# Transposing x for 16 tiles of a shared MLP on VectorE instead of TensorE, with its loads in quarters

## The chip, the cores and the metric

One core of one Trainium2 chip runs the whole program. The metric is the device time of one execution in microseconds (us), as the median of several runs. A profile is one execution of its own, taken by the hardware profiler; its time is given beside its span.

## What is computed

x has 4096 rows (32 tiles of 128) of 512 numbers. A first layer adds, for each row, the two best of 8 experts and a shared MLP; a second layer sends its result through the two best of 8 plain matrices; the sum with x is the output. All in float32.

```python
def _moe_forward(hidden_states, g, wt, wg, w_gate, w_up, w_down, sw_gate, sw_up, sw_down):
    ...
    gp = _leaky(jnp.einsum('th,ehm->etm', x, w_gate))
    up = jnp.einsum('th,ehm->etm', x, w_up)
    y_all = jnp.einsum('etm,emh->eth', gp * up, w_down)
    y_sel = y_all[topk_idx, jnp.arange(T)[:, None], :]
    y = (y_sel * topk_w[..., None]).sum(1).reshape(b, s, h)
    p = _leaky(hidden_states @ sw_gate) * (hidden_states @ sw_up) @ sw_down
    y = y + p
    ...
def _L0_ffn_ref(inputs, Wg, We, be):
    ...
    y = jnp.einsum('bsd,eod->bseo', inputs, We) + be
    return jnp.einsum('bseo,bse->bso', y, cw)
x = x + _L0_ffn_ref(_L0_cond_ref(x, cond_64, ...), ...)
```

## The kernel before

There is no scheduler: each engine runs a program written out by hand, in that order, and semaphores are the only ties between engines. A product in float32 is three passes over a high and a low part (`PASSES`), so each operand has a `hi` copy (ScalarE) and a `lo` remainder (VectorE).

The stages, with their place in the profile:

- to 183 us: loads, router scores, and the shared MLP of tiles 0 to 15, in blocks of 4 tiles (`UNITS`);
- 183 to 536 us, the slots: 71 slots (`NS`) of 128 gathered rows go through their expert. `cond_step` on each engine is one slot. Its rows are loaded in four quarters by SP (`load_slot`) and transposed by one VectorE instruction (`turn_rows`, L1919), a block transpose of 32x32 pieces, for which the expert weights lie in memory order `(p k)`;
- 527 to 753 us, the middle: tiles 16 to 31 (`HALF` to `NT`-1) go through the shared MLP, one per step (`mid_step`, then the loop over `MID_ROUTE` to `MID_END`), while the first layer's results are gathered and combined. "Step j" below is the step that multiplies tile j. In steps 17 to 24 two combined tiles of the first half (`combine`, numbers c = 0 to 15) go beside tile j; from step 20 (on VectorE from 19) also the tile's own combination (`combine_own`) with a lag of 3 (`OWN_LAG`). Steps 25 to 33 also split the second layer's matrices in quarters (`turn_we` on TensorE, `we_high` on ScalarE, `we_low` on VectorE, three quarters q0, q1, q2 a step) and route the second layer's first half (`route(1, ...)`, one part a step);
- from 753 us: the second layer, its two halves, and the output.

The names that the change touches, all in the middle:

- `s_turn(j, b)` on TensorE (L975 in the profile, tile name `ps_xT<-ident,rows`): four 128x128 transposes of the rows of tile j into the bank `ps_xT`. It stands at the start of step j-1, ahead of `s_gate_up(j-1, b, 0)`. `s_turn(16)` stands after the matrices of slot 69 have been started and before `turn_hidden(70)`.
- `s_rows_hi` (ScalarE, L1372 `rows_T<-ps_xT`) and `s_rows_lo` (VectorE, L1859) read that bank and make the two copies for `s_gate_up` (TensorE, L1060 `ps_gu<-sh_w,rows_T`). ScalarE goes on with `s_leaks`, VectorE with `s_hidden`; `s_gate_up(j, b, 0)` waits until `s_hidden(j-1)` is done.
- `load_x`: SP loads tiles 16 and 17 after the slots' transposes are done (`turned[0]` at `NS`), between its stores of slots 67 and 68; ScalarE's queue issues the loads of tiles 18 to 31, that of tile j+3 behind `s_rows_hi(j+1)` in step j. One DMA of 256 KB each.
- `turn_y`, `copy_y`, `score_y`: a combined tile is transposed by TensorE (L975 `ps_yT<-ident,c_y`), copied by ScalarE (L1372 `y_T<-ps_yT`) and multiplied by the second router (L1197). `turn_own` and `score_own` do it for own tiles.
- in steps 25 to 33 `own()`, in the middle of the second `s_gate_up`, waits until `we_low(q0)` of the same step is done, since both use the bank `ps_yT`:

```python
                def own():

                    pe.wait_ge(we_lo, min((j - MID_ROUTE) * WE_STEP + 1, WE_BESIDE * KC))
                    turn_own(n, j - OWN_LAG - 1)
```

- `load_shared`, `load_shared_part`: loads of the shared weights for the middle, in `(k p)` order.

Of the kernel before, what the change touches and what calls it, by code (L numbers as in the profile page):

```python
# [34 lines left out]
P = 128  # L35
# [7 lines left out]
def moe_kernel(nc, x, cond, wt, wg, w_gate, w_up, w_down, sw_gate, sw_up, sw_down, Wg, We, be, out):  # L43
    B, S, D = x.shape
# [54 lines left out]
    with ExitStack() as ctx:  # L99
# [471 lines left out]
        def _(sp):  # L571
# [18 lines left out]
            def load_x(j, b, first=False):  # L590
                if not first:
                    sp.wait_ge(s_turned, j - 1 - KEPT)
                sp.dma_start(rows[:, b, :], xf[bass.ds(j * P, P), :]).then_inc(s_x_loaded[b], 16)
# [70 lines left out]
            def load_shared_part(n, k):  # L664
                w = (sw_gate, sw_up, sw_down)[n]
                sp.dma_start(sh_raw[:, n * KC + k, :], w[k * P:(k + 1) * P, :]).then_inc(shared_loaded[n], 16)
# [9 lines left out]
            load_shared([0])  # L676
# [4 lines left out]
            for j in range(HALF, HALF + 2):  # L681
                load_x(j, j % 2, first=True)
            for s in range(NS - 3, NS):
                cond_step(s, s % 2)

# [286 lines left out]
        def _(pe):  # L972
# [94 lines left out]
            def s_turn(j, b, first=False):  # L1067
                pe.wait_ge(s_x_loaded[b], turns(j - KEPT, b))
                if not first:
                    pe.wait_ge(s_hi, j - KEPT)  # L1070
                    pe.wait_ge(s_lo, j - KEPT)
                turn(ps_xT, rows[:, b, :]).then_inc(s_turned, 1)

# [107 lines left out]
            for s in range(NS - 1, NS + 2):  # L1181
                if s < NS:
                    gate_up(s, s % 2)
                if s == NS:
                    pe.wait_ge(hi_done[0], NS)
                    pe.wait_ge(lo_done[0], NS)
                    s_turn(HALF, 0, first=True)
                if s - 1 < NS:
                    turn_hidden(s - 1)
                down(s - 2, s % 2)  # L1190
# [49 lines left out]
            def mid_step(j, b, n, first=False, down=True, own=True, first_down=False):  # L1240

                c = (j - HALF) * 2 - 2
                s_turn(j + 1, 1 - b)
# [18 lines left out]
            s_turn(HALF + 1, 1)  # L1262
# [107 lines left out]
        def _(act):  # L1370
# [152 lines left out]
            for s in range(NS - 1, NS + 2):  # L1523
                if s < NS:
                    leak_slots(s, s % 2)
                if s - 1 < NS:
                    hidden_T(s - 1)
                if s == NS - 1:
                    act.wait_ge(gu_done, NS)
                    split_shared(1, [0])  # L1530
                if s == NS:
                    s_rows_hi(HALF, 0)
                    load_x(HALF + 2, 0)
                if s == NS + 1:
                    split_shared(1, [1])
                result(s - 2, s % 2)
# [29 lines left out]
            load_x(HALF + 3, 1)  # L1566
# [63 lines left out]
        def _(dve):  # L1630
# [319 lines left out]
            run(dve, cond_step, 2, NS - 1, 2)  # L1950
            hidden(NS - 1, (NS - 1) % 2)
# [45 lines left out]
            def mid_step(j, b, n, own=True, first_own=False, turned_own=1):  # L1997
# [26 lines left out]
            s_hidden_lo(sh[1], j - 1)  # L2024
            for j in range(MID_ROUTE, MID_END):
# [122 lines left out]
```

## Time and profile before

| | |
|---|---|
| median of 3 runs (range) | 1062.27 us (1061.59 to 1063.29) |
| the profiled execution: time, span, mean granted clock | 1061.34 us, 1059.5 us, 0.978 |
| TensorE (PE) busy, share of the span | 993.9 us, 94% |
| VectorE (DVE) | 618.6 us, 58% |
| ScalarE (ACT) | 311.1 us, 29% |
| GpSimd (POOL) | 327.2 us, 31% |
| the 64 transposes of x in the middle, TensorE | 10.1 us busy, 282 ns mean |
| the 71 block transposes of slots, VectorE | 78.6 us busy, 1107 ns mean |

Matmuls overlap each other, so their mean durations don't add up; how long a group holds TensorE is read from the starts of what stands before and behind it in the timeline. Times of the profile count from the span's start.

### The profile page before, as it was taken

The page shows a single profiled execution, that of the slowest core. Times are in us where ns is not written, and L with a number is a line of the kernel's source. Part 1 is how long each engine was busy: PE and PEld are TensorE (multiplying, and loading weights), DVE is VectorE, ACT ScalarE, POOL GpSimd, SP SyncE. Part 2 cuts the span into 40 slices and gives each one's busy share as a digit, 9 for nine tenths or more (in the row PEclk, how much of TensorE's full clock was granted, in tenths as well). Part 3 has the DMA queues.
Part 4 walks back from the last instruction along what each step waited for, and adds up shares of the span by engine and source line. Part 5 has one row for each costly group of instructions (what it writes and reads, how often), then busy time and mean ns, then how long its engine had stood idle before and what let it go on. Part 6 is the DMA issues. An engine that isn't in the chain of part 4 may idle for free.

```text
span 1059.5 us, 17782 instructions
## 1 busy us (share of the span) xinstructions
PE 993.9 (94%) x4720; PEld 765.1 (72%) x4721; DVE 618.6 (58%) x1017; ACT 311.1 (29%) x588; POOL 327.2 (31%) x378
## 2 busy tenths in 40 slices
PE   7999999799999999999989999999899999999940
PEld 6788888566666666666668888888778888778830
DVE  5778653755555555555465555776656544556637
ACT  4412224433333333333342222332411111111100
POOL 0000023333333333100046431112365556565510
PEclk9999999899999999999999999999999999999985
DMA  9711256889878778633468774444744466889799
GB/s 321 253 62 42 80 167 228 267 266 264 256 240 240 250 240 250 205 116 106 144 202 294 235 254 138 140 120 140 247 155 155 150 199 213 307 304 318 227 328 374
DMA packets 143559, 225.10 MB, mean 212 GB/s; under 512 B 14856, under 2 KB 75784, under 8 KB 143384
## 3 DMA queue, kind: packets, MB, share of 16 engines
q1 hardware_dynamic: 112496, 123.77, 35.2%
q0 software_dynamic: 28944, 97.01, 28.7%
q10 hardware_dynamic: 2072, 3.71, 1.2%
q8 instruction: 27, 0.44, 0.2%
q14 instruction: 20, 0.16, 0.1%
HBM read 145.79 MB, written 78.64 MB: 212 GB/s over the span
## 4 chain that ended last, share of the span: by engine, by line
PE 87%; DMA 6%; DVE 3%; issue 2%; ACT 1%; POOL 1%; ACTq 0%; SPq 0%; DVEq 0%; POOLq 0%
PE ps_gu L1060 34%; PE ps_o L1060 22%; PE ps_o L1157 11%; PE ps_hT L975 2%; DMA last_z<-z_rows 2%; PE ps_gu L975 2%; PE ps_o L1108 2%; PE ps_xT L975 2%; PE ps_yT L975 2%; PE ps_o L1007 1%; PE ps_r L1197 1%; PE ps_r L1035 1%; PE ps_yT L1108 1%; PE ps_hT L1108 1%; DMA bias<-in_L_ffn_be 1%
## 5 line engine op out<-in xcount | busy, mean ns | idle before, releaser
L1060 PE MATMUL ps_o<-ffn_w,rows_T 128*128 x936 | 237.5, 403 | 4.3 <-issue 2.2
L1060 PE MATMUL ps_gu<-gu_w,rows_T 128*128 x852 | 239.4, 430 | 1.8 <-DVE rows_T L1859 1.3
L1060 PEld LDWEIGHTS ps_gu<-gu_w,rows_T 128*128 128x128 f32 x852 | 161.7, 190 | 68.0 <-issue 35.1
L1060 PEld LDWEIGHTS ps_o<-ffn_w,rows_T 128*128 128x128 f32 x936 | 170.6, 189 | 42.3 <-issue 6.9
L853 POOL DMA_INDIRECT gather_ring<-in_x,idx x71 | 71.9, 1013 | 292.0 <-DMA x_slots<-gather_ring 178.7
L1157 PE MATMUL ps_o<-down_w,hid_T 128*128 x284 | 133.9, 594 | 1.1 <-ACT hid_T L1372 0.6
L1859 DVE TENSOR_TENSOR rows_T<-ps_xT,rows_T 128x512 fp32r<-128x512 f32 x126 | 86.9, 689 | 73.7 <-ACT rows_T L1372 73.2
L1372 ACT ACTIVATE rows_T<-ps_xT 128x512 fp32r<-128x512 f32 x126 | 76.0, 603 | 112.9 <-PE ps_xT L975 105.7
L1060 PE MATMUL ps_gu<-sh_w,rows_T 128*128 128x512 f32 x384 | 99.4, 406 | 0.6 <-DVE s_hid L1875 0.5
L1060 PE MATMUL ps_gu<-x_T,sh_w 128*128 128x512 f32 x384 | 91.1, 391 | 0.0
L853 POOL DMA_INDIRECT slot_rows<-y_rows,idx x78 | 77.6, 995 | 32.4 <-issue 24.2
L1060 PEld LDWEIGHTS ps_gu<-x_T,sh_w 128*128 128x128 f32 x384 | 71.6, 188 | 15.0
L1919 DVE STREAM_TRANSPOSE ps_xT<-rows 128x512 f32<-128x512 f32 x71 | 78.6, 1107 | 6.5 <-DMA rows<-x_slots 2.7
L1060 PEld LDWEIGHTS ps_gu<-sh_w,rows_T 128*128 128x128 f32 x384 | 70.0, 190 | 15.5 <-issue 1.2
L1925 DVE TENSOR_TENSOR leak<-leak,ps_gu 128x256 f32<-128x256 f32 x71 | 29.9, 421 | 78.2 <-ACT leak L1477 78.2
L1157 PEld LDWEIGHTS ps_o<-down_w,hid_T 128*128 128x128 f32 x284 | 48.4, 190 | 36.3 <-issue 36.3
L874 POOL COPY cols<-pos 128x2 uint32 (+1 forms) x16 | 3.0, 186 | 195.5 <-DMA cond_slots<-res 100.4
L1372 ACT ACTIVATE hid_T<-ps_hT 128x256 f32<-128x256 f32 x71 | 27.4, 386 | 110.8 <-PE ps_o L1157 110.4
L1477 ACT ACTIVATE leak<-ps_gu 128x256 f32<-128x256 f32 x71 | 27.3, 384 | 99.6 <-PE ps_gu L1060 97.1
L2053 DVE TENSOR_TENSOR res<-ps_o,bias 128x512 f32<-128x512 f32 x40 | 27.6, 691 | 46.4 <-PE ps_o L1060 40.8
L1372 ACT ACTIVATE rows_T<-ps_gu 128x512 fp32r<-128x512 f32 x39 | 23.4, 600 | 105.0 <-PE ps_gu L975 105.0
L956 POOL DMA_INDIRECT z_rows<-res,z_index x40 | 39.5, 988 | 46.9 <-DVE res L2053 45.3
(202 smaller groups left out, 1319.8 us busy)
## 6 DMA issues: line engine op xcount, KB each, us to landing
rows<-x_slots SPq DMA_DIRECT2D x284, 64.0 KB
cond_slots<-res SPq DMA_DIRECT2D x71, 256.0 KB
x_slots<-gather_ring POOLq DMA_DIRECT2D x35, 512.0 KB, 5.6
we_raw<-in_L_ffn_We SPq DMA_DIRECT2D x32, 256.0 KB, 4.2
fin_z<-z_rows SPq DMA_DIRECT2D x16, 512.0 KB, 7.1
last_z<-z_rows SPq DMA_DIRECT2D x16, 512.0 KB, 7.5
x_in<-in_x SPq DMA_DIRECT2D x7, 1024.0 KB, 7.7
y_rows<-c_y SPq DMA_DIRECT2D x17, 256.0 KB, 3.3
```

What stands on the lines that cost most here:

```text
L853: nc.gpsimd.indirect_dma_start(out=dst, out_offset=None, in_=src, in_offset=bass.IndirectOffsetOnAxis(ap=column, axis=0)).then_inc(done, 16)
L956: nc.gpsimd.indirect_dma_start(out=z_rows[n - 1], out_offset=bass.IndirectOffsetOnAxis(ap=z_index[n][:, s:s + 1], axis=0), in_=z_bank[g % ...
L975: ins = pe.transpose(dst[:, c * P:(c + 1) * P], src[:, c * P:(c + 1) * P], ident[:, :])
L1060: ins = pe.matmul(dst, lhs(l, c), rhs(r, c), start=n == 0, stop=n == len(steps) - 1)
L1108: ins = pe.matmul(ps_p[t], rows_T[:, u % 2, l, t, :], sh_w[:, 2, r, m, :], start=m + n == 0, stop=m == KC - 1 and n == len(PASSES) - 1)
L1157: ins = pe.matmul(ps_o[b], hid_T[:, 0, c, :], down_w[:, bass.ds(e, 1), c, :].rearrange("p a n -> p (a n)"), start=c == 0, stop=c == MC - 1)
L1372: return nc.scalar.activation(dst, src, ACT.Copy)
L1477: nc.scalar.activation(leak[:, :], ps_gu[b][:, 0:M], ACT.Copy, scale=LEAKY_SLOPE).then_inc(leak_done, 1)
L1859: return tt(buf[:, 1, :, :].rearrange("p c n -> p (c n)"), bank, buf[:, 0, :, :].rearrange("p c n -> p (c n)").bitcast(F32), ALU.subtract)
L1919: nc.vector.transpose(ps_xT.rearrange("p (c g i) -> p c g i", c=KC, g=P // QUARTER), rows[:, b, :].rearrange("p (g j c) -> p c g j", g=P / ...
L1925: tt(leak[:, :], leak[:, :], ps_gu[b][:, 0:M], ALU.max).then_inc(max_done, 1)
L2053: tt(z_bank[place], ps_o[pair(n, b)], bias[:, bass.ds(e, 1), :].rearrange("p a n -> p (a n)"), ALU.add).then_inc(res_ready[n], 1)
```

## The change

The transposes of x for tiles 16 to 31 leave TensorE. VectorE does them with the block transpose of the slots: tile 16 ahead of `hidden(70)`, tile 17 behind `s_rows_lo(16)`, tile 18 behind the first two `combine`, and tile j+2 as the last instruction of step j from then on. Each load of a tile of x becomes four DMAs of 64 KB in 512-byte pieces (`load_quarters`), and SP also issues the loads of tiles 18 and 19. The shared gate and up weights are loaded in `(p k)` order, which the block transpose needs.

```diff
+        def load_quarters(eng, dst, src, done):
+
+            src = src.rearrange("(g i) (a f) -> a i g f", g=P // QUARTER, f=P)
+            for a in range(D // P):
+                eng.dma_start(dst[a * QUARTER:(a + 1) * QUARTER, :].rearrange("p (g f) -> p g f", f=P),
+                              src[a]).then_inc(done, 16)
...
             sp.wait_ge(turned[0], NS)
             for j in range(HALF, HALF + 2):
-                load_x(j, j % 2, first=True)
+                load_x(j, j % 2)
             for s in range(NS - 3, NS):
                 cond_step(s, s % 2)
+                if s > NS - 3:
+                    j = HALF + 2 + s - (NS - 2)
+                    sp.wait_ge(s_turned, j - 1 - KEPT)
+                    load_x(j, j % 2)
...
                 if s == NS:
-                    pe.wait_ge(hi_done[0], NS)
-                    pe.wait_ge(lo_done[0], NS)
-                    s_turn(HALF, 0, first=True)
...
             def mid_step(j, b, n, first=False, down=True, own=True, first_down=False):
                 c = (j - HALF) * 2 - 2
-                s_turn(j + 1, 1 - b)
                 s_gate_up(j, b, 0)
...
             def load_x(j, b):
-                act.dma_start(rows[:, b, :], xf[bass.ds(j * P, P), :]).then_inc(s_x_loaded[b], 16)
+                load_quarters(act, rows[:, b, :], xf[bass.ds(j * P, P), :], s_x_loaded[b])
...
             run(dve, cond_step, 2, NS - 1, 2)
+            def s_turn(j, b, first=False):
+                dve.wait_ge(s_x_loaded[b], turns(j - KEPT, b, each=16 * (D // P)))
+                if first:
+                    dve.wait_ge(hi_done[0], NS)
+                    dve.wait_ge(lo_done[0], NS)
+                else:
+                    dve.wait_ge(s_hi, j - KEPT)
+                    dve.wait_ge(s_lo, j - KEPT)
+                nc.vector.transpose(ps_xT.rearrange("p (c g i) -> p c g i", c=KC, g=P // QUARTER),
+                                    rows[:, b, :].rearrange("p (g j c) -> p c g j", g=P // QUARTER, c=KC)
+                                    ).then_inc(s_turned, 1)
+
+            s_turn(HALF, 0, first=True)
             hidden(NS - 1, (NS - 1) % 2)
...
                 combine((j - HALF) * 2 + 1, 1, n + 2)
+                s_turn(j + 2, b)
...
             s_rows_lo(HALF, 0)
+            s_turn(HALF + 1, 1)
             split_shared(1, [1])
...
             for c in range(2):
                 combine(c, c, first=True)
+            s_turn(HALF + 2, 0)
```

In the order of instructions the change shows at three places. A row's L number is a line of its own file, so the same line has another number in the two.

VectorE where the slots end and the middle begins; `leak` and `hid` are slot 70's. Before:

```order
L1925 TENSOR_TENSOR leak<-leak,ps_gu 128x256 [waits leak_done]
L1929 TENSOR_TENSOR hid<-leak,ps_gu 128x256 [waits hid_turned,max_done]
L1661 TENSOR_TENSOR sh_w<-sh_raw,sh_w 128x2048 [waits sw_hi]
L1859 TENSOR_TENSOR rows_T<-ps_xT,rows_T 128x512 [waits s_hi]
L1661 TENSOR_TENSOR sh_w<-sh_raw,sh_w 128x2048 [waits sw_hi]
L1859 TENSOR_TENSOR rows_T<-ps_xT,rows_T 128x512 [waits s_hi]
```

With the change:

```order
L1951 STREAM_TRANSPOSE ps_xT<-rows 128x512 [waits lo_done0,hi_done0,s_x_loaded0]
L1917 TENSOR_TENSOR leak<-leak,ps_gu 128x256 [waits leak_done]
L1921 TENSOR_TENSOR hid<-leak,ps_gu 128x256 [waits hid_turned,max_done]
L1653 TENSOR_TENSOR sh_w<-sh_raw,sh_w 128x2048 [waits sw_hi]
L1851 TENSOR_TENSOR rows_T<-ps_xT,rows_T 128x512 [waits s_hi]
L1951 STREAM_TRANSPOSE ps_xT<-rows 128x512 [waits s_lo,s_hi,s_x_loaded1]
L1653 TENSOR_TENSOR sh_w<-sh_raw,sh_w 128x2048 [waits sw_hi]
L1851 TENSOR_TENSOR rows_T<-ps_xT,rows_T 128x512 [waits s_hi]
```

Slot 70's two operations now stand behind an instruction that waits for a load of x.

VectorE from `combine(1)` on, into step 17 (`c_p`, `c_y` are the two halves of a `combine`). Before:

```order
L1958 SCALAR_TENSOR_TENSOR c_p<-c_y_103,share_63,c_p 128x512 [waits c_gathered1,c_p_loaded1]
L1964 SCALAR_TENSOR_TENSOR c_y<-c_y_103,share_63,c_p 128x512 [waits c_half]
L1859 TENSOR_TENSOR rows_T<-ps_xT,rows_T 128x512 [waits s_hi]
L1870 TENSOR_TENSOR s_leak_96<-s_leak_96,ps_gu 128x512 [waits s_leak_done]
L1875 TENSOR_TENSOR s_hid_97<-s_leak_96,ps_gu 128x512 [waits s_hid_turned,s_gu_done,s_max_done]
```

With the change:

```order
L1963 SCALAR_TENSOR_TENSOR c_p<-c_y_103,share_63,c_p 128x512 [waits c_gathered1,c_p_loaded1]
L1969 SCALAR_TENSOR_TENSOR c_y<-c_y_103,share_63,c_p 128x512 [waits c_half]
L1951 STREAM_TRANSPOSE ps_xT<-rows 128x512 [waits s_lo,s_hi,s_x_loaded0]
L1851 TENSOR_TENSOR rows_T<-ps_xT,rows_T 128x512 [waits s_hi]
L1862 TENSOR_TENSOR s_leak_96<-s_leak_96,ps_gu 128x512 [waits s_leak_done]
L1867 TENSOR_TENSOR s_hid_97<-s_leak_96,ps_gu 128x512 [waits s_hid_turned,s_gu_done,s_max_done]
```

The transpose of tile 18 stands behind `combine(1)`, which waits for its gathers.

ScalarE in step 17, the same in every later step up to 28 (`s_turned` is raised by the transpose). Before:

```order
L1372 ACTIVATE rows_T<-ps_xT 128x512 [waits s_gu_done,s_turned]
L1464 DMA rows<-in_x 128x512
L1414 ACTIVATE s_leak_96<-ps_gu 128x512 [waits s_hid_done,s_gu_done]
L1372 ACTIVATE y_T<-ps_yT 128x512 [waits y_turned]
L1372 ACTIVATE s_hid_T_98<-ps_hT 128x512 [waits s_p_done,s_hid_turned]
```

With the change:

```order
L1367 ACTIVATE rows_T<-ps_xT 128x512 [waits s_gu_done,s_turned]
L550 DMA rows<-in_x 32x4x128 x4
L1409 ACTIVATE s_leak_96<-ps_gu 128x512 [waits s_hid_done,s_gu_done]
L1367 ACTIVATE y_T<-ps_yT 128x512 [waits y_turned]
L1367 ACTIVATE s_hid_T_98<-ps_hT 128x512 [waits s_p_done,s_hid_turned]
```

ScalarE's order stays, but the engine that raises `s_turned` is another, and four issues stand where one stood.

## Rows read from the trace of the kernel before

**Rows 1.** The page, part 4: the chain that ended last, by engine.
```profile
PE 87%; DMA 6%; DVE 3%; issue 2%; ACT 1%; POOL 1%; ACTq 0%; SPq 0%; DVEq 0%; POOLq 0%
```

**Rows 2.** Busy time by stretch: PE, PEld, DVE, ACT, POOL (instructions), clock, DMA share, GB/s.
```profile
580.00:600.00 20.00, 19.90 (x124) 17.20 (x123) 9.35 (x14) 5.08 (x10) 10.04 (x14) 1.00 0.76 248
680.00:700.00 20.00, 19.76 (x112) 16.24 (x111) 15.33 (x39) 7.83 (x15) 2.37 (x4) 1.00 0.48 145
```

**Rows 3.** Timeline of PE, start of step 21: start, length, line, operation.
```profile
590.85 0.60 PE L975 MATMUL ps_xT<-ident,rows 128*128 128x128 f32 x4
591.20 3.04 PE L1060 MATMUL ps_gu<-sh_w,rows_T 128*128 128x512 f32 x12
```

**Rows 4.** Tile rows, 500 to 560 us: ns min/median/max of each line; landing in us.
```profile
L613 SPq DMA_DIRECT2D rows<-x_slots x12: 317/400/449, 502.8 to 513.3; - x12
L1919 DVE STREAM_TRANSPOSE ps_xT<-rows x5: 1093/1094/1121, 500.3 to 519.3; 128x512 f32<-128x512 f32 x5
L1464 ACTq DMA_DIRECT2D rows<-in_x x4: 334/346/373, 533.1 to 553.5; - x4
...
DMA to landing us min/median/max: 2.7/3.2/4.3
```

**Rows 5.** Timeline of DVE in step 21; in brackets the idle time and its releaser.
```profile
591.98 0.75 DVE L1964 SCALAR_TENSOR_TENSOR c_y<-c_y,share,c_p 128x512 f32<-128x512 f32 x1 [0.23 <-DVE c_p L1958]
...
595.66 0.75 DVE L1975 SCALAR_TENSOR_TENSOR o_y<-o_z,share,ps_o 128x512 f32<-128x512 f32 x1 [2.33 <-PE ps_yT L975]
```

**Rows 6.** Timeline of SP: the loads of tiles 16 and 17.
```profile
526.08 0.92 SPq L593 DMA_DIRECT2D rows<-in_x  x2
```

**Rows 7.** Timeline of DVE: first operation of `hidden(70)`, the last slot.
```profile
527.95 0.42 DVE L1925 TENSOR_TENSOR leak<-leak,ps_gu 128x256 f32<-128x256 f32 x1 [3.86 <-ACT leak L1477]
```

**Rows 8.** Timeline of PE: `turn_hidden(70)`.
```profile
530.06 0.41 PE L975 MATMUL ps_hT<-ident,hid 128*128 128x128 f32 x2 [0.19 <-ACT hid_T L1372]
```

**Rows 9.** The chain that ended last, in order of time, 536 to 558 us: start, length, what.
```profile
542.95 1.74 POOL token_col L860
...
550.71 0.76 DVE c_y L1964
...
551.52 1.06 PE ps_yT L975 x4
...
553.53 3.73 PE ps_gu L1060 x12
557.25 0.79 PE ps_r L1197 x8
```

**Rows 10.** DMA issues of the whole program: line, count, KB each, median us to landing.
```profile
p_rows<-res SPq DMA_DIRECT2D x16, 256.0 KB, 2.2
```

**Rows 11.** Timeline of ACT in step 17: `s_leaks(17)` and `copy_y(0)`.
```profile
545.66 0.60 ACT L1414 ACTIVATE s_leak<-ps_gu 128x512 f32<-128x512 f32 x1 [2.95 <-PE ps_gu L1060]
549.35 0.60 ACT L1372 ACTIVATE y_T<-ps_yT 128x512 f32<-128x512 f32 x1 [3.08 <-PE ps_yT L975]
```

**Rows 12.** Busy time, half a microsecond before tile 18, columns as in group 2.
```profile
552.00:552.50 0.50, 0.50 (x4) 0.49 (x3) 0.50 (x2) 0.00 (x0) 0.50 (x1) 0.50 0.89 352
```

**Rows 13.** Timeline of DVE: `s_rows_lo(27)` in step 26, `we_low(q1)` in step 28.
```profile
658.90 0.68 DVE L1859 TENSOR_TENSOR rows_T<-ps_xT,rows_T 128x512 fp32r<-128x512 f32 x1
...
692.79 0.68 DVE L1995 TENSOR_TENSOR ffn_w<-ps_yT,ffn_w 128x512 fp32r<-128x512 f32 x1
```

**Rows 14.** Timeline of ACT in step 26: `we_high(q0)` and the copy for `score_own`.
```profile
659.94 0.60 ACT L1372 ACTIVATE ffn_w<-ps_yT 128x512 fp32r<-128x512 f32 x1 [1.19 <-PE ps_yT L1228]
...
663.93 0.59 ACT L1372 ACTIVATE y_T<-ps_yT 128x512 f32<-128x512 f32 x1
```

**Rows 15.** Timeline of PE: `turn_own` and `score_own` in step 26, q2 in step 28.
```profile
662.55 0.60 PE L975 MATMUL ps_yT<-ident,o_y 128*128 128x128 f32 x4
...
664.82 0.96 PE L1197 MATMUL ps_yT<-gate_T,y_T 128*128 128x8 f32 x8
...
693.62 0.63 PE L1228 MATMUL ps_yT<-ident,we_raw 128*128 128x128 f32 x4 [0.17 <-DVE ffn_w L1995]
```

More of the change, by code:

```diff
@@ L588, in _, with load_x @@
             load_shared()
[L590 to L593, printed above, removed]
+            def load_x(j, b):
+                load_quarters(sp, rows[:, b, :], xf[bass.ds(j * P, P), :], s_x_loaded[b])
             def store_p(j, b):
@@ L665, in load_shared_part @@
                 w = (sw_gate, sw_up, sw_down)[n]
-                sp.dma_start(sh_raw[:, n * KC + k, :], w[k * P:(k + 1) * P, :]).then_inc(shared_loaded[n], 16)
+                part = w[k * P:(k + 1) * P, :] if n == 2 else w.rearrange("(p k) m -> p k m", k=KC)[:, k, :]
+                sp.dma_start(sh_raw[:, n * KC + k, :], part).then_inc(shared_loaded[n], 16)
             sp.wait_ge(gu_lo, GU_ALL)
@@ L675, in _ @@
                 slot_step(s, s % 4)
-            load_shared([0])
+            sp.dma_start(sh_raw[:, 0:KC, :], sw_gate.rearrange("(p k) m -> p k m", k=KC)).then_inc(shared_loaded[0], 16)
             for s in range(last, NS - 3):
@@ L1064, in expert_of @@
                 return pe.value_load(expert[n][0:1, bass.ds(s, 1)], min_val=0, max_val=E - 1)
[L1067 to L1072, printed above, removed]
             def s_gate_up(j, b, n, mid=None):
@@ L1183, in _ @@
                     gate_up(s, s % 2)
-                if s == NS:
-                    pe.wait_ge(hi_done[0], NS)
-                    pe.wait_ge(lo_done[0], NS)
-                    s_turn(HALF, 0, first=True)
                 if s - 1 < NS:
@@ L1260, in mid_step @@
                 turn_y(n + 1, c + 1, 1)
-            s_turn(HALF + 1, 1)
             for n in range(2):
@@ L1276, in _ @@
                 n = y_before(j - HALF)
-                if j + 1 < NT:
-                    s_turn(j + 1, (j + 1) % 2)
                 def quarter(k):
@@ L1532, in _ @@
                     s_rows_hi(HALF, 0)
-                    load_x(HALF + 2, 0)
                 if s == NS + 1:
@@ L1565, in _ @@
             s_rows_hi(HALF + 1, 1)
-            load_x(HALF + 3, 1)
             s_leaks(sh[1], HALF)
@@ L2024, in _ @@
             s_hidden_lo(sh[1], j - 1)
+            s_turn(j + 2, j % 2)
             for j in range(MID_ROUTE, MID_END):
@@ L2040, in _ @@
                     we_low(quarters[2])
+                if j + 2 < NT:
+                    s_turn(j + 2, j % 2)
             for k, q in enumerate(WE_LAST):
```

## The prediction

> **What bounds the kernel now.** I read the chain of waits first: nine tenths of it are TensorE, so the kernel is a stream of matmuls with gaps [rows 1]. Busy time by stretch says the same of the middle: in 20 us PE works 19.8 to 19.9, VectorE 9 to 15, ScalarE 5 to 8 [rows 2]. What leaves TensorE there is gained whole, as long as the others stay ahead of it. The timelines then show where they are barely ahead: where slots and middle meet (527 to 554 us), and in the steps that split the second layer's matrices (from 657 us). Both engines that get work here run in order, so I ask of every moved instruction what stands behind it.
>
> The sum is made against the profiled execution, 1061.34 us. The median of the runs is 0.93 us above it, which I add at the end.
>
> **What is removed.** Sixteen times four transposes of x. In step 21 the transposes start at 590.85 and the first matmul behind them at 591.20 [rows 3]: each tile holds TensorE for 0.35 us. 16 x 0.35 = 5.6 us would be the whole gain. Where TensorE waits anyway, nothing is gained.
>
> **VectorE in the full steps (20 to 24).** The transpose of a tile takes 1.09 us there [rows 4]. In step 21 VectorE ends the second `combine` at 592.73 and idles 2.33 us before the own tile's combination at 595.66 [rows 5]. Transpose (1.1), ScalarE's copy (0.7 with its wait) and `s_rows_lo` (0.7) need 2.5 us from 592.65 and end at about 595.1. The next operation waits for TensorE until 595.3, when that is 0.35 earlier. So it fits, with 0.2 us left, and these five steps gain 5 x 0.35 = 1.75 us. Four issues on ScalarE delay `s_leaks` there by some 1.2 us, which nothing waits for.
>
> The Trainium skill, page "VectorE: DVE Perf Modes", section "Rules for kernel authors", says to transpose 128x128 on TensorE where a PSUM destination will do; that speaks against this change. If VectorE bound the step, the sum would be the rule's, worked out with the rivals below. The rows above decide otherwise for the full steps, since VectorE has an idle gap that holds the 1.1 us.
>
> **The head, first piece: slot 70.** SP issues the loads of tiles 16 and 17 from 526.08 [rows 6]. Now they are eight. An issue on SP takes 0.32 to 0.45 us, 0.40 in the middle [rows 4], so the fourth starts at 526.08 + 3 x 0.40 = 527.3. A load of x landed 2.7 us or more after its issue [rows 4]; I take 2.7 since a quarter is small, and tile 16 is there at 530.0. The transpose ends at 531.1. Behind it on VectorE stands `hidden(70)`, which began at 527.95, two operations of 0.42 [rows 7]. It ends at 532.0, and `turn_hidden(70)` starts at 532.05 instead of 530.06 [rows 8]: **2.0 us later**. Slot 70's result, its store, the gathers of `combine` on GpSimd and their landing follow from it one by one, as the chain has it up to `combine(1)` [rows 9]. TensorE's next `s_gate_up` has 0.35 less ahead of it, and one GpSimd copy of 1.74 us already waits within that chain [rows 9]; of the 2.0 I carry 1.7 to the end of `combine(1)`, E, at 551.47 before.
> Bounds: the quickest DMA of the middle landed in 2.2 us [rows 10]; with issues 0.32 apart, tile 16 is there 0.75 earlier. With 0.45 and 3.2 us it is 0.65 later.
>
> The Trainium skill, page "DMA: Bandwidth & Descriptors", section on the anatomy of one DMA, puts a transfer at about 2.0 us plus its bytes at 436 GB/s. By this, as an estimate, 64 KB land in 2.15 us and the sum is 0.55 us less; its 2.6 us for 256 KB lies between the two landings used here, 2.2 and 2.7 us.
>
> **The head, second piece: tile 18.** Before, `gate_up(18)` started at 553.53, that is at E + 2.06 [rows 9]. ScalarE had long copied tile 18, done `s_leaks(17)` at 545.66 and copied y 0 at 549.35 [rows 11]. Now the transpose of tile 18 stands behind `combine(1)`, and ScalarE's copy of it stands ahead of both. TensorE sits in `score_y(0)`, ahead of `turn_y(1)` and `gate_up(18)`, until ScalarE gets there. From E: transpose 1.1; four issues on ScalarE, each 0.35 and taken 0.40 apart, 1.6 [rows 4]; `s_leaks` 0.5; `copy_y(0)` 0.65; `score_y(0)` 0.8 [rows 9]; `turn_y(1)` at the slow clock, as before, 0.95 [rows 9]. Together E + 5.6, so 3.55 us more. With 1.7, `gate_up(18)` starts at 558.8, **5.25 us late**.
> The clock: the granted clock is at half (1.2 of 2.4 GHz) at 552 us, behind gaps of TensorE [rows 12]. So the old start of `gate_up(18)` already pays: 3.73 us for 12 matmuls against 3.04 later [rows 3, 9]. I count the same loss again. Below: none, 0.7 gained. Above: the new gap before `turn_hidden(70)` brings another fall; a half clock for 3.5 us is at most 1.75 us.
> Tile 19's transpose ahead of `gate_up(19)` is gone: 5.25 - 0.35 = 4.9. The five full steps: 4.9 - 1.75 = 3.15.
>
> **Steps 25 to 30.** Step 25 gains nothing: TensorE waits for ScalarE's copy behind the transposes there. Steps 29 and 30 issue no load and gain 0.35 each: -0.7. Steps 26 to 28 have a new chain. In step 26 `s_rows_lo(27)` started at 658.90 [rows 13]; the transpose starts there now and ends at 660.0. ScalarE copies, issues four loads (until 661.6) and only then does `we_high(q0)`, at 661.7 instead of 659.94 [rows 14]. `we_low(q0)` ends at 663.0. `turn_own` waits for it by `own()`, and would start at 662.55 - 0.35 = 662.2 [rows 15]: 0.85 us of stall.
> Behind `we_low(q0)` VectorE does a part of `route`. In step 26 that part holds an exponential on ScalarE ahead of the copy for `score_own`; the copy at 663.93 [rows 14] becomes 665.75, and `score_own`, at 664.82 [rows 15], 666.4: +1.55 for the step. Step 27: 0.85 - 0.35 = +0.5. Step 28 has the longest part; `we_low(q1)` ended at 693.47 [rows 13], and q2 already waited 0.17 us for it [rows 15]. It comes 1.8 later, so the step loses +1.7. Together 3.75. Bounds: issues of 0.34 take off 0.6; 0.45 adds 0.5.
>
> The weights in `(p k)` order move the same bytes and are there long before they are used: 0.
>
> **Sum.** 3.15 + 3.75 - 0.7 = +6.2 us: 1061.34 + 6.2 = 1067.5, and with 0.93 a median of **1068.4 us**. Its own range by the bounds: low -0.75 - 0.2 - 0.7 - 0.6 = -2.25, high 0.65 + 0.15 + 1.75 + 0.5 = +3.05, so 1066.2 to 1071.5.
>
> **The rivals.**
> *ScalarE's issues don't hold it (steps 26 to 28 free).* For: a single issue started 0.05 us ahead of its copy in the old timeline, so issues overlap work. Against: four are longer than one copy. These steps then gain 0.35 each: 3.15 - 1.05 - 0.7 = +1.4, a median of 1063.7.
> *Faster: the head costs nothing.* TensorE idles in the head already, and the chain through the gathers might be late anyway. It decides at `copy_y(0)`: if ScalarE does it near 549.4 as before, and `we_low(q0)` stays ahead of `turn_own`, all steps but 25 gain: tiles 18 to 25 in 7 steps and tiles 27 to 31 in 5, 12 x 0.35 = -4.2, 1058.1. Against: ScalarE and VectorE run in order, and the listing has tile 18 behind `combine(1)`.
> *VectorE is the bound.* Each tile then costs what VectorE's transpose takes above TensorE's, 1.1 - 0.35 = 0.75, 16 times: +12, 1074.3. The rule on transposes above would come to this. Against: the idle time in [rows 5].
> *The gain isn't there.* The transposes were hidden in the stream and nothing comes back, while the head and the steps cost the same: the 16 tiles' counted gains (0.35 + 1.75 + 0.7, and 0.35 in each of 3 steps, 3.85) fall away: +10, 1072.3. Against: the starts in [rows 3].
>
> **How the numbers follow.** About 0.2%, 2.1 us, is what a measurement of this kernel can tell from no change. My sum has 0.72; free steps 26 to 28 have 0.12, of which three quarters lie within 0.2%; faster has 0.08; VectorE as the bound 0.03; no gain 0.05. Slower: 0.72 + 0.03 + 0.03 + 0.05 = 0.83. Same: 0.09. Faster: 0.08. The range runs from 1063.3, below the rival of free steps, to 1071.5, the top of my own bounds.
>
> **What would show it.** In the profile of the changed kernel: `turn_hidden(70)` some 2 us later behind a VectorE transpose that waited for `rows<-in_x`; a gap of TensorE of about 6 us in front of `score_y(0)`, released by ScalarE's `y_T`; a first `gate_up` of tile 18 about 5 us late; full steps 0.35 us shorter; in steps 26 to 28 `turn_own` released by VectorE's `ffn_w`. Wrong would be: `copy_y(0)` ahead of the copy of tile 18 in time, a transpose of tile 16 that ends before 529, or full steps that are no shorter or that wait for VectorE.

## The result

The changed kernel takes 1073.03 us (median of 6 runs, 1071.01 to 1075.10), the kernel before 1062.24 us beside it (6 runs): **1.0095 times as long, 95% interval 1.0073 to 1.0117**, 10.8 us slower. The forecast had the sign and most of the places, but 1068.4 us and a top of 1071.5: 4.6 us too little. The profiled execution of the changed kernel spans 1071.2 us against 1059.5.

Where the 11.7 us arise is read from the starts of the first `s_gate_up` matmuls of each tile in TensorE's timeline:

| start of | before | after | later by | forecast |
|---|---|---|---|---|
| tile 18 | 553.53 | 561.80 | 8.27 | 5.25 |
| tile 19 | 566.06 | 575.39 | 9.33 | 4.9 |
| tile 24 | 631.14 | 638.33 | 7.19 | 3.15 |
| tile 29 | 694.44 | 705.70 | 11.26 | 6.55 |
| tile 31 | 719.52 | 730.90 | 11.38 | 6.2 |
| end of the span | 1059.5 | 1071.2 | 11.7 | 6.2 |

So the head is 4.4 us worse than forecast, the full steps 0.4 better, the rest 1.5 worse.

**The head, slot 70.** The timeline of VectorE in the changed kernel (start, length, engine, line, operation, tiles; in brackets the idle time and what ended it) answers to [rows 7], and TensorE's to [rows 8]:

```profile
529.37 1.12 DVE L1951 STREAM_TRANSPOSE ps_xT<-rows 128x512 f32<-128x512 f32 x1 [5.52 <-DMA rows<-in_x]
530.39 0.41 DVE L1917 TENSOR_TENSOR leak<-leak,ps_gu 128x256 f32<-128x256 f32 x1
```
```profile
531.31 0.44 PE L985 MATMUL ps_hT<-ident,hid 128*128 128x128 f32 x2 [2.11 <-DVE hid L1921]
532.16 3.52 PE L1160 MATMUL ps_o<-down_w,hid_T 128*128 x4 [0.41 <-ACT res L1367]
...
559.32 1.88 PE L1196 MATMUL ps_r<-gate_T,y_T 128*128 128x8 f32 x8 [7.28 <-ACT y_T L1367]
561.05 1.09 PE L985 MATMUL ps_yT<-ident,c_y 128*128 128x128 f32 x4
561.80 5.22 PE L1070 MATMUL ps_gu<-sh_w,rows_T 128*128 128x512 f32 x12
```

VectorE waits 5.52 us for tile 16's load, and `turn_hidden(70)` is 1.25 us late. The four matmuls of `down` behind it took 1.98 us before and take 3.52 now. Busy time by stretch of the changed kernel (columns as in [rows 2], the clock third from the end) says why:

```profile
533.00:534.00 1.00, 1.00 (x3) 0.48 (x2) 0.81 (x1) 0.00 (x0) 0.00 (x0) 0.50 0.58 215
...
557.00:558.00 1.00, 0.00 (x0) 0.00 (x0) 0.49 (x1) 0.00 (x0) 0.77 (x1) 0.50 0.97 293
...
565.00:566.00 1.00, 1.00 (x4) 0.81 (x3) 0.60 (x1) 0.37 (x1) 0.86 (x1) 0.50 1.08 285
```

The granted clock is at 0.50 (1.2 of 2.4 GHz) behind the idle 2.11 us, and again from 557, within the idle 7.28 us, until 566. `score_y(0)` takes 1.88 us instead of 1.06, the first `s_gate_up(18)` 5.22 instead of the 3.73 of [rows 9].

**From slot 70 to `combine(1)`.** SyncE and GpSimd of the changed kernel:

```profile
537.57 2.53 SPq L550 DMA_DIRECT2D rows<-in_x  x4
540.14 0.44 SPq L644 DMA_DIRECT2D cond_slots<-res  x1
```
```profile
545.16 2.25 POOL L870 COPY token_col<-pos 128x2 uint32<-128x2 uint32 x1
```

Slot 70's result is ready at 539.4 (ScalarE's copy of it, 538.81 plus 0.61), but its store is issued at 540.14, behind the four issues of tile 18's load. GpSimd's copy, 1.74 us in [rows 9], takes 2.25, beside VectorE's split at 545.09 to 547.37. `combine(1)` ends at 555.1, 3.7 us later than before. The chain that ended last has two more terms, the landing of slot 70's store and of the gathers of `combine(1)` (start, length, what). The kernel before, then the changed kernel:

```profile
536.71 3.45 DMA cond_slots<-res
...
546.12 3.71 DMA c_y<-cond_slots,token_col
```
```profile
540.14 2.24 DMA cond_slots<-res
...
548.85 4.65 DMA c_y<-cond_slots,token_col
```

So the 3.7 us are, from row to row: 1.25 (`turn_hidden(70)`), 1.5 (`down`), 0.7 (the store's issue), 1.2 less (the store lands sooner), 0.5 (GpSimd's copy) and 0.9 (the gathers land later).

The Trainium skill, page "SBUF — State Buffer", section "SBUF: two separate sides", says that a GpSimd operation that reads SBUF and a VectorE operation with two SBUF inputs exclude each other for a whole instruction. The traces agree: the copy takes 0.2 us where it starts ahead of the split, and ends with the split where it starts behind it.

**From `combine(1)` to tile 18.** ScalarE of the changed kernel, answering to [rows 11]:

```profile
556.17 0.60 ACT L1367 ACTIVATE rows_T<-ps_xT 128x512 fp32r<-128x512 f32 x1 [12.66 <-DVE ps_xT L1951]
556.18 1.91 ACTq L550 DMA_DIRECT2D rows<-in_x  x4
558.18 0.60 ACT L1409 ACTIVATE s_leak<-ps_gu 128x512 f32<-128x512 f32 x1 [1.42 <-issue]
558.68 0.59 ACT L1367 ACTIVATE y_T<-ps_yT 128x512 f32<-128x512 f32 x1
```

That is the forecast's chain, link by link: transpose, copy, four issues, `s_leaks(17)`, `copy_y(0)`, which came at 549.35 before.

**The full steps** are 0.43 us shorter on average, (9.33 - 7.19) / 5: tile 21 to tile 22 took 604.53 - 591.20 = 13.33 us and takes, in TensorE's timeline of the changed kernel, 12.89.

```profile
599.68 3.05 PE L1070 MATMUL ps_gu<-sh_w,rows_T 128*128 128x512 f32 x12
...
612.57 3.05 PE L1070 MATMUL ps_gu<-sh_w,rows_T 128*128 128x512 f32 x12
```

**Steps 26 to 28** have the forecast waits. TensorE and then ScalarE in the changed kernel, against [rows 14, 15]:

```profile
670.44 0.66 PE L985 MATMUL ps_yT<-ident,o_y 128*128 128x128 f32 x4 [0.68 <-DVE ffn_w L2000]
...
673.68 1.06 PE L1196 MATMUL ps_yT<-gate_T,y_T 128*128 128x8 f32 x8 [0.75 <-ACT y_T L1367]
...
705.32 0.63 PE L1227 MATMUL ps_yT<-ident,we_raw 128*128 128x128 f32 x4 [1.34 <-DVE ffn_w L2000]
```
```profile
667.24 0.60 ACT L1367 ACTIVATE rows_T<-ps_xT 128x512 fp32r<-128x512 f32 x1 [1.79 <-DVE ps_xT L1951]
667.24 1.77 ACTq L550 DMA_DIRECT2D rows<-in_x  x4
669.06 0.60 ACT L1367 ACTIVATE ffn_w<-ps_yT 128x512 fp32r<-128x512 f32 x1 [1.23 <-issue]
```

The quarter q0 has been transposed by 666.9 there, and `we_high(q0)` starts at 669.06, when the issues are through.

### The profile page after: what moved, and what is told of

Same layout as the page of the kernel before. It is cut to its first block, busy times and chain, and to the rows that moved or that the text cites. A ratio compares the mean times of both kernels' runs of the same rounds, so it can differ in the third digit from the quotient of the medians.

```text
span 1071.2 us, 17742 instructions
## 1 busy us (share of the span) xinstructions
PE 991.8 (93%) x4656; PEld 759.0 (71%) x4657; DVE 635.7 (59%) x1033; ACT 310.6 (29%) x588; POOL 327.3 (31%) x378
## 4 chain that ended last, share of the span: by engine, by line
PE 85%; DMA 5%; DVE 4%; issue 2%; ACT 1%; POOL 1%; ACTq 1%; SPq 0%; DVEq 0%; POOLq 0%
PE ps_gu L1070 33%; PE ps_o L1070 23%; PE ps_o L1160 11%; DMA last_z<-z_rows 2%; PE ps_gu L985 2%; PE ps_hT L985 2%; PE ps_o L1111 2%; PE ps_yT L985 2%; PE ps_xT L985 2%; PE ps_o L1017 1%; PE ps_r L1196 1%; PE ps_r L1045 1%; PE ps_yT L1111 1%; PE ps_hT L1111 1%; PE ps_yT L1196 1%
```

## Experiments

Theory: the loss sits in three places, the wait for tile 16, the transpose of tile 18 behind `combine(1)`, and the four issues ahead of `we_high`; what the first two cost beyond the forecast is TensorE's clock behind its own gaps. No kernel here leaves work out; the fills add matmuls whose results nobody reads. Times are set against the kernel before on the same chip, as a ratio with its 95% interval. "Against the changed kernel" is the difference of two such ratios times 1062 us, and so less sure than either: with both intervals it carries some 3 us either way. By the medians alone e1, e4, e13, e14 and e15 are not, or only just, told from the changed kernel; what they say is read from their timelines. In the profiles, the part behind the last transposes of `s_hid` (from 732.63 on in the kernel before), which no edit touches, takes from 323.7 us (e9) to 330.1 (e6), so a difference of a few us between two spans can lie there too.

| run | median us | ratio to the kernel before | against the changed kernel |
|---|---|---|---|
| changed kernel | 1073.03 | 1.0095 (1.0073 to 1.0117) | |
| e1 hidden(70) first | 1070.47 | 1.0065 (1.0042 to 1.0088) | -3.2 |
| e2 tile 18 first | 1067.42 | 1.0033 (1.0010 to 1.0057) | -6.6 |
| e3 issues behind | 1069.28 | 1.0055 (1.0030 to 1.0080) | -4.2 |
| e4 both gaps filled | 1069.26 | 1.0067 (1.0043 to 1.0091) | -3.0 |
| e5 e1, e2, e3 together | 1060.93 | 0.9984 (0.9969 to 0.9999) | -11.8 |
| e6 split behind combine(1) | 1064.07 | 1.0019 (1.0004 to 1.0034) | -8.1 |
| e7 e6 with fill | 1063.51 | 1.0017 (1.0003 to 1.0030) | -8.3 |
| e8 kernel before, order of e6 | 1063.71 | 1.0030 (1.0009 to 1.0050) | |
| e9 e5, new order | 1062.22 | 1.0005 (0.9983 to 1.0026) | -9.6 |
| e10 e9, late split | 1061.46 | 0.9992 (0.9973 to 1.0011) | -10.9 |
| e11 e10 with fill | 1062.17 | 1.0007 (0.9991 to 1.0023) | -9.3 |
| e12 kernel before, order of e10 | 1060.05 | 0.9977 (0.9962 to 0.9992) | |
| e13 first gap filled | 1069.73 | 1.0065 (1.0047 to 1.0084) | -3.2 |
| e14 second gap filled | 1070.69 | 1.0077 (1.0056 to 1.0098) | -1.9 |
| e15 load of tile 18 behind | 1071.46 | 1.0072 (1.0053 to 1.0091) | -2.4 |

**e1: tile 16's transpose behind `hidden(70)`.**

```diff
-            s_turn(HALF, 0, first=True)
             hidden(NS - 1, (NS - 1) % 2)
+            s_turn(HALF, 0, first=True)
```

> The changed kernel with VectorE's transpose of tile 16 behind hidden(70) instead of ahead of it. Theory (the wait for tile 16's load holds slot 70, and the gap it makes costs TensorE its clock): turn_hidden(70) starts near 529.8 again instead of 531.3, the four matmuls behind it take 2.0 us instead of 3.5, combine(1) ends about 3 us earlier, and the whole is 3 us (2.5 to 4) faster than the changed kernel. Rival (the end of combine(1) is set by SyncE's load of tile 18 ahead of the last store and by GpSimd's copy behind VectorE's split): at most 1 us faster.

TensorE's timeline of e1:

```profile
529.75 0.41 PE L985 MATMUL ps_hT<-ident,hid 128*128 128x128 f32 x2 [0.62 <-ACT hid_T L1367]
530.62 1.98 PE L1160 MATMUL ps_o<-down_w,hid_T 128*128 x4 [0.46 <-issue]
```

`turn_hidden(70)` is back, the matmuls behind it take 1.98 us again, and `combine(1)` ends at 551.8, 3.3 us earlier. The load still stands where it stood; what cost was that slot 70 waited for it.

**e2: tile 18's transpose ahead of `s_hidden(16)`.**

```diff
             s_rows_lo(HALF + 1, 1)
+            s_turn(HALF + 2, 0)
             s_hidden(sh[1], HALF, first=True)
...
                 combine(c, c, first=True)
-            s_turn(HALF + 2, 0)
```

> The changed kernel with VectorE's transpose of tile 18 ahead of s_hidden(16), so that neither it nor ScalarE's copy and issues stand behind combine(1). Theory (score_y(0) waits for ScalarE, which waits for that transpose): copy_y(0) comes near 552 instead of 558.7, gate_up(18) starts some 5 us earlier (near 557) and its first 12 matmuls take 3.7 us or less instead of 5.2: 6.5 us (5 to 7.5) faster than the changed kernel. Rival (TensorE waits there for combine(1) and the gathers anyway): at most 2 us faster.

TensorE's timeline of e2:

```profile
553.10 1.06 PE L1196 MATMUL ps_r<-gate_T,y_T 128*128 128x8 f32 x8 [0.69 <-ACT y_T L1367]
554.50 0.66 PE L985 MATMUL ps_yT<-ident,c_y 128*128 128x128 f32 x4 [0.34 <-DVE c_y L1969]
556.51 4.58 PE L1070 MATMUL ps_gu<-sh_w,rows_T 128*128 128x512 f32 x12 [1.35 <-DVE s_hid L1867]
```

The gain is the 6.5 us expected, and the rival falls. The 7.28 us gap is 0.69, `s_gate_up(18)` starts 5.3 us earlier; its 4.58 us were expected to be 3.7. And a new wait shows, 1.35 us for `s_hidden(17)` on VectorE. In the kernel before the four transposes of tile 19 lay in that same wait: there they cost nothing, so removing them gains nothing there.

**e3: the issues behind `we_high(q0)`.**

```diff
-                if j + 3 < NT:
-                    load_x(j + 3, (j + 3) % 2)
                 if quarters[0] is not None:
                     we_high(quarters[0])
+                if j + 3 < NT:
+                    load_x(j + 3, (j + 3) % 2)
                 route(1, j - MID_ROUTE)
```

> The changed kernel with ScalarE's four issues in the steps that split the second layer's matrices (tiles 29 to 31) moved behind we_high(q0). Theory (the issues hold ScalarE 1.8 us ahead of we_high, and so turn_own): the idle times of 0.68, 0.75, 0.67, 0.66 and 1.34 us ahead of turn_own, score_own and the third quarter in steps 26 to 28 go, 4.0 us (3 to 4.2) faster than the changed kernel. Rival (VectorE's transpose at the end of the step delays we_low): 1 us faster at most, with the same idle times behind ffn_w.

It gained 4.2 us, the theory's 4.0; in the profile the three steps from tile 26 to tile 29 are 3.4 us shorter, and the waits of `turn_own` are gone. Two others stay, in TensorE's timeline of e3 (steps 26 and 28):

```profile
672.26 1.06 PE L1196 MATMUL ps_yT<-gate_T,y_T 128*128 128x8 f32 x8 [0.45 <-ACT y_T L1367]
...
701.76 0.63 PE L1227 MATMUL ps_yT<-ident,we_raw 128*128 128x128 f32 x4 [1.05 <-DVE ffn_w L2000]
```

So the rival has a share. From the start of `s_gate_up(26)` to `we_low(q0)` it was 2.75 us before (657.82 to 660.57), 5.13 in the changed kernel (664.56 to 669.69) and is 3.91 in e3 (664.37 to 668.28): of the 2.38 us, ScalarE's issues are 1.22. The other 1.16 I put down to VectorE's transpose, which stands ahead of both copies there (1.12 us); no run tries it alone.

**e4, e13, e14: the gaps filled.** Matmuls of constant operands into a bank that is free there, in both gaps, the first alone, the second alone:

```diff
+            def fill(bank, count):
+                for i in range(count):
+                    pe.matmul(bank, gu_w[:, 0, 0, 0, 0:P], gu_w[:, 0, 0, 0, :], start=True, stop=True)
...
+                if s == NS:
+                    fill(ps_gu[1], 8)
                 if s - 1 < NS:
                     turn_hidden(s - 1)
...
+                if first:
+                    fill(ps_o[0], 28)
                 score_y(n, c)
```

> The changed kernel with matmuls whose results nobody reads in TensorE's two long gaps: 8 ahead of turn_hidden(70), 28 ahead of score_y(0). Theory (TensorE's clock halves behind its gaps): the four matmuls of down behind turn_hidden(70) take 2.0 us instead of 3.5, score_y(0) 1.0 instead of 1.9, gate_up(18) 3.05 instead of 5.2, and the whole is 4 us (3 to 4.6) faster than the changed kernel. Rival (they are slow because of what they wait for, not of the clock): within 1 us of the changed kernel.

> The changed kernel with 8 matmuls that nobody reads ahead of turn_hidden(70) alone. Theory (the first fall of the clock is carried through the store, the gathers and GpSimd's copy, which then comes ahead of the split as in e4): down behind turn_hidden(70) takes 2.0 us instead of 3.5, combine(1) ends 4 us earlier (near 551), score_y(0) and gate_up(18) still run at half clock, 4 us (3 to 4.7) faster than the changed kernel. Rival (the fall costs its own 1.5 us and no more): 1.5 us (1 to 2) faster.

> The changed kernel with 28 matmuls that nobody reads ahead of score_y(0) alone. Theory (the second fall costs what score_y(0) and gate_up(18) take longer): combine(1) ends near 555 as in the changed kernel, score_y(0) takes 1.0 us instead of 1.9 and gate_up(18) 3.05 instead of 5.2, 3 us (2 to 3.5) faster than the changed kernel. Rival (nothing of the second gap reaches the end): within 1 us of it.

TensorE's timeline of e4:

```profile
531.86 1.98 PE L1160 MATMUL ps_o<-down_w,hid_T 128*128 x4 [0.42 <-ACT res L1375]
...
556.44 0.95 PE L1202 MATMUL ps_r<-gate_T,y_T 128*128 128x8 f32 x8
557.25 0.64 PE L985 MATMUL ps_yT<-ident,c_y 128*128 128x128 f32 x4
557.64 3.05 PE L1070 MATMUL ps_gu<-sh_w,rows_T 128*128 128x512 f32 x12
```

With added work the median is some 3 us lower, about what the two intervals leave open, and the profiled span 4.3; each slow group is back at its full-clock length. For the second gap that is the fill's doing, as far as seven executions tell: unfilled, at 4.3 to 7.3 us, it was followed by a `score_y(0)` of 1.88 us in all five profiled executions that have it (the changed kernel, e1, e3, e13, e15); filled, in neither of two (0.95 and 1.06). e4 also shows what the first fall carries along. There slot 70's result comes earlier, GpSimd's copy gets ahead of the split (0.20 us instead of 2.25), and `combine(1)` ends at 550.4, 4.8 us earlier, though the fall itself is only 1.5. e13 ends `combine(1)` at 551.0, as its theory has it, with `score_y(0)` (1.88) and `s_gate_up(18)` (4.08) still slow; its median gained 3.2, between theory and rival, and alone would not decide.

e14 gained 1.9, less than expected. In its profile the middle ends 4.0 us earlier than in the changed kernel (last transposes of `s_hid` at 740.01 and 744.04), but the part behind it takes 2.2 us more. It showed something else, too. Its first gap is as long as the changed kernel's, its instructions up to there are the same, and yet in its execution the clock did not fall. TensorE's timeline and the clock of e14:

```profile
531.62 0.44 PE L985 MATMUL ps_hT<-ident,hid 128*128 128x128 f32 x2 [2.07 <-DVE hid L1927]
532.47 1.98 PE L1160 MATMUL ps_o<-down_w,hid_T 128*128 x4 [0.41 <-ACT res L1373]
```
```profile
533.00:534.00 1.00, 1.00 (x4) 0.38 (x2) 1.00 (x1) 0.00 (x0) 0.00 (x0) 1.00 0.70 262
```

So a gap of 2.1 us may or may not cost the clock: in four executions with it the matmuls behind it are slow (3.52 us in the changed kernel, 3.46 in e2 and e3, 3.22 in e15), in one they are not. That the first fill kept the clock in e4 and e13 is therefore likely, not shown; what the fall costs where it comes is shown by the rows.

**e15: tile 18's load behind the store of slot 70.**

```diff
             for s in range(NS - 3, NS):
                 cond_step(s, s % 2)
-                if s > NS - 3:
-                    j = HALF + 2 + s - (NS - 2)
-                    sp.wait_ge(s_turned, j - 1 - KEPT)
-                    load_x(j, j % 2)
+            for j in range(HALF + 2, HALF + 4):
+                sp.wait_ge(s_turned, j - 1 - KEPT)
+                load_x(j, j % 2)
```

> The changed kernel with SyncE's load of tile 18 behind the store of slot 70 instead of ahead of it. Theory (the four issues hold that store by 0.7 us): the store is issued 0.7 us earlier, combine(1) ends 0.7 us earlier, 0.7 us (0.3 to 1.5) faster than the changed kernel. Rival (the store is early enough anyway): no difference in the start of the gathers.

It gained 2.4 us, more than the 0.7 of the issues. This execution ran late from before the head (`turn_hidden(70)` at 535.24), so distances count: from there to GpSimd's first copy it is 10.0 us, 11.1 in the changed kernel, and to the end of `combine(1)` 20.7 against 23.8. GpSimd's timeline of e15 has the reason, the second `token_col` copy ahead of the split:

```profile
548.00 0.20 POOL L869 COPY token_col<-pos 128x2 uint32<-128x2 uint32 x1
```

One microsecond at the start of the gathers decides whether two more are lost at the copy. The intervals leave room for much less than 2.4.

**e5: the three moves together.**

> The changed kernel with the three moves together: hidden(70) ahead of the transpose of tile 16, the transpose of tile 18 ahead of s_hidden(16), the four issues behind we_high(q0). Theory (the three places carry the whole loss, and the 0.43 us in each full step is a gain of its own): 2 us (0.5 to 3.5) faster than the kernel before. Rival (VectorE's extra 1.1 us a tile costs elsewhere what the steps gain): within 0.5 us of the kernel before, or slower.

1060.93 us, 0.16% under the kernel before, with an interval that only just leaves out no change. The three singles add up to 14.0 us, together they are 11.8. In the profiles most of that difference is `s_gate_up(18)`: e1 and e2 shorten it (4.33 and 4.58 us instead of 5.22), e5 does not (5.32), the clock is low under it there too. From tile 19 to tile 24 the profile of e5 is 2.1 us shorter than the kernel before, from tile 26 to tile 29 it is 1.1 longer, with waits of 0.44 and 1.03 us left in steps 26 and 28. Its span, 1059.8 us, is not shorter than the 1059.5 before, so where the 0.16% lie no profile shows.

**e6, e7, e8: a new order in the head.** e6 is e5 with tile 18's load ahead of the store of slot 68 and this order on VectorE (`begun` leaves out of step 17 what is done already):

```diff
-            split_shared(1, [2])
-            for c in range(2):
-                combine(c, c, first=True)
+            combine(0, 0, first=True)
+            s_rows_lo(HALF + 2, 0)
+            s_hidden(sh[1], HALF + 1)
+            combine(1, 1, first=True)
+            split_shared(1, [2])
```

> The kernel of e5 with a new order on VectorE in the head: combine(0), s_rows_lo(18), s_hidden(17), combine(1), and only then the split of the third shared matrix; and SyncE's load of tile 18 ahead of the store of slot 68. Theory (combine(1) is late by GpSimd's copy, which waits for that split, and gate_up(18) by s_hidden(17), which stands behind combine(1)): GpSimd's copy takes 0.2 us instead of 2.0, gate_up(18) starts 2.5 us earlier than in e5, and the whole is 4.5 us (3 to 6) faster than the kernel before. Rival (TensorE is not free earlier, or the split comes late for s_down_own(16)): no faster than e5.

> The kernel of e6 with two matmuls that nobody reads ahead of score_y(0) and two ahead of turn_y(1). If TensorE's clock still falls behind the small gaps there, gate_up(18) takes 3.05 us instead of 3.7 or more and this is 0.5 to 1.5 us faster than e6; if it does not, within 0.5 us of e6, or slower by what the four matmuls take, 1 us at most.

> The kernel before, its transposes on TensorE as they were, with only the order on VectorE of e6: combine(0), s_rows_lo(18), s_hidden(17), combine(1), split of the third shared matrix. It tells what of e6 is the order and what the transposes on VectorE. Theory: gate_up(18) 2.5 us earlier, 2.5 us (1 to 3.5) faster than the kernel before, and so some 2 us slower than e6. Rival (what e6 gains over the kernel before is the order alone): as fast as e6.

The theories of e6 and e8 fell. The first copy did shrink to 0.20 us, but TensorE asks for that split at the start of step 18, and the split now met GpSimd's next copy. TensorE's and GpSimd's timeline of e6:

```profile
554.59 4.56 PE L1071 MATMUL ps_gu<-sh_w,rows_T 128*128 128x512 f32 x12 [1.55 <-DVE sh_w L1654]
```
```profile
552.39 2.18 POOL L871 COPY token_col<-pos 128x2 uint32<-128x2 uint32 x1 [2.33 <-DVE c_y L1970]
```

e8 has the same two rows (a wait of 1.54 us for `sh_w`, a copy of 2.18). e7 came out like e6: its fills stand ahead of that new wait, and the clock falls behind it.

**e9 to e12: the split elsewhere.** e9 keeps the split ahead of `combine(0)`; e10 puts it behind `s_hidden_lo(16)` and TensorE's wait for it ahead of `s_down_own`:

```diff
                 s_hidden_lo(sh[1], j - 1)
+                if begun:
+                    split_shared(1, [2])
                 combine((j - HALF) * 2 + 1, 1, n + 2)
...
-                if t == 2:
-                    pe.wait_ge(sw_lo, 6)
...
+                    if first_down:
+                        pe.wait_ge(sw_lo, 6)
                     s_down_own(j - 2, b, first=first_down)
```

> The kernel of e5 with SyncE's load of tile 18 ahead of the store of slot 68, and on VectorE s_rows_lo(18) and s_hidden(17) between combine(0) and combine(1); the split of the third shared matrix stays ahead of both. Theory (in e6 only the split's new place cost, since TensorE asks for it ahead of gate_up(18)): gate_up(18) follows turn_y(1) at once, some 1.9 us earlier than in e5, and the whole is 3 us (2 to 5) faster than the kernel before. Rival (the order itself costs): no faster than e5, within 0.5 us of the kernel before.

> The kernel of e9 with the split of the third shared matrix behind s_hidden_lo(16) and TensorE's wait for it moved from the start of step 18 to s_down_own(16), where it is used. Theory (GpSimd's copy is held by the split): the copy takes 0.2 us, combine(1) ends before score_y(0), TensorE has no gap but the one ahead of score_y(0) there, keeps its clock, and the whole is 5 us (3.5 to 7) faster than the kernel before. Rival (the split now holds another of GpSimd's copies or combine(3)): no faster than e9.

> The kernel of e10 with two matmuls that nobody reads ahead of score_y(0). If the clock still falls in e10 behind the 0.69 us gap there, this is 0.5 to 2 us faster than e10; if not, within 0.5 us of it.

> The kernel before, its transposes on TensorE, with the order on VectorE and the late split of e10. It tells what of e10 is the order alone. Theory: 2.5 us (1 to 4) faster than the kernel before and 2.5 us slower than e10. Rival (e10's gain is the order alone): as fast as e10.

In the profiles `s_gate_up(18)` now runs at full clock, 3.04 us in e9 and 3.05 in e10 to e12. The medians of e9 to e11 do not follow: none can be told from the kernel before, nor from e5. In e10 and e11 a later wait took the place (2.47 and 1.82 us ahead of the next step's `score_y`). The split holds one of GpSimd's copies there (1.53 and 2.01 us), but the wait does not come from it: the gathers of `combine(3)` were issued ahead of that copy. The chain that ended last in e10, in order of time:

```profile
553.46 5.43 DMA c_y<-cond_slots,token_col
...
560.43 1.12 DVE ps_xT L1952
...
563.99 0.60 ACT y_T L1368
...
564.64 1.29 PE ps_r L1197 x8
```

It is the chain of tile 18 over again, one step on: the transpose of tile 19 on VectorE stands behind `combine(3)`, and ScalarE's copy of it and four issues stand ahead of the copy that `score_y` waits for. In e12, where TensorE transposes tile 19, the same gathers land 7.83 us after their issue, and `score_y` does not wait.

e9's profiled execution spans 1054.5 us, but 3.1 of the 5.0 us that it is below the kernel before lie behind the middle, and its 12 runs lie in two groups (six from 1056.4 to 1060.2, six from 1064.3 to 1067.9); what parts them no run here tells. Of these four only **e12, the kernel before with that order and its transposes left on TensorE, beats the kernel before beyond its interval: 1060.05 us, 2.4 us less.** Its profile is 3.6 us shorter, 1.5 of it in the middle. It is not slower than e10, so the rival of that test stands: with the order mended, the transposes on VectorE show no gain.

## Why the prediction was right and wrong

- *0.35 us for each tile in the full steps*: right and a little small, 0.43. VectorE's idle gap held the transpose, so the rival "VectorE is the bound" fell; its number, +12, was near the result by accident. Nearer still, and also by accident, was "the gain isn't there" (1072.3): it fails in the full steps, but holds in part in steps 26 to 30, as shown below. The Trainium skill's rule on transposes (page "VectorE: DVE Perf Modes", section "Rules for kernel authors") points the right way for the whole, but not by VectorE's own time, which the shorter full steps show was free there.
- *Head, first piece: of the 2.0 us I carry 1.7 to the end of `combine(1)`*: this step failed. `turn_hidden(70)` was even earlier than forecast (531.31, not 532.05), since tile 16 landed sooner: the fourth issue, three times 0.47 behind 525.85, is at 527.3, and the transpose starts 2.1 us later, not 2.7. The estimate from the Trainium skill, page "DMA: Bandwidth & Descriptors", 2.15 us, was the better one, though the section has it for transfers issued from GpSimd and this one is SyncE's. But `combine(1)` came 3.7 us late, not 1.7. Missing were 1.5 us of clock under `down` (named as a bound, not counted; e1, e13), the four issues of tile 18's load ahead of the last store (not named at all; e15), and GpSimd's copy, which I had seen at 1.74 us and let stand as slack when it is a race against the split (0.2 or 2.25; e4, e15). The two landings nearly cancel.
- *Head, second piece: `gate_up(18)` at E + 5.6*: right in its chain (e2 undoes it), short in size: E + 6.7. `score_y(0)` at half clock holds TensorE for 1.73 us instead of 0.8 (559.32 to 561.05), and the four issues took 1.9 to 2.0 us, not 1.6.
- *"I count the same loss again" for the clock*: failed. Before, TensorE was at half clock for 3.5 us behind short gaps; behind 7.28 us of idleness `s_gate_up(18)` took 5.22 us instead of 3.73 (e14: 3.05 with the gap filled).
- *Steps 26 to 28, +3.75*: the waits stand where forecast, and the chain with its transpose and issues was right (e3: 1.22 us for the issues, 1.16 for the rest). But from tile 26 to tile 29 it is 36.62 us before and 41.14 now, 4.5 more, where these terms with tile 29's 0.35 gave 3.4. The 0.35 that the forecast takes off in each step came back only in small part, for the reason that follows.
- *Steps 29 and 30, -0.7*: this step failed, nothing came back (11.26 at tile 29, 11.38 at tile 31). In the kernel before, the transposes of x stood in a wait. `turn_we(q)` waits for `we_low` of the quarter before, and the quarter between the two halves of `s_gate_up` starts 1.75 us behind the first half in the changed kernel (718.30 to 720.05 in step 30). Before, it is 1.48 in step 30, with transposes of x ahead of it, but 1.75 in step 31, which has none. TensorE's timeline of the kernel before:

```profile
707.21 1.65 PE L1060 MATMUL ps_gu<-sh_w,rows_T 128*128 128x512 f32 x6
708.69 0.60 PE L1228 MATMUL ps_yT<-ident,we_raw 128*128 128x128 f32 x4
...
719.52 1.65 PE L1060 MATMUL ps_gu<-sh_w,rows_T 128*128 128x512 f32 x6
721.27 0.63 PE L1228 MATMUL ps_yT<-ident,we_raw 128*128 128x128 f32 x4
```

So without the transposes TensorE reaches that wait earlier and stands in it 0.27 us longer. The second half of `s_gate_up` shows it in steps 26 to 30: it starts 1.84 us behind the first before, 2.13 now. Of the 0.43 us of a full step some 0.14 is left there.

- Some 0.3 us more lie behind tile 31; I did not follow them.

## What to carry to other kernels

An operation that is free where its engine idles is not free in the few places where the engine runs in order ahead of something awaited: list, for each place it lands, what stands behind it on its engine and on the queue of each DMA that it brings, and move those few ahead before judging the rest. Where the removed instruction stood in a wait, its removal gains nothing: look for a step of the same kind that has no such instruction (step 31 here). Price a gap in TensorE's stream with the clock behind it, from rows that show matmuls at either level, and as a range, since the same gap may cost it or not. Where a copy on GpSimd races a long VectorE operation, a delay of one microsecond can cost two more.

## What the runs showed of the hardware

The same gap of 2.1 us, with the same instructions ahead of it, left the granted clock at 1.00 in one execution and brought it to 0.50 in four. And matmuls that nobody reads, put into two gaps, were followed by groups at full clock (`s_gate_up(18)` 3.05 us instead of 5.22) and did not make the kernel slower (1.0067 against 1.0095 of the kernel before).
